# First attention, output projection, gate/up, down and qkv in one block, with the output weights over the heads' dead buffers

**Profiler page.** One profiled execution on the slowest core, in us unless ns is written; L12 is line 12 of the kernel. 1 busy time (PEld: TensorE's weight loads), 2 busy tenths in 40 slices (PEclk: granted clock), 3 DMA queues, 4 the chain that ended last, 5 costly groups with the idle time before them and its releaser, 6 DMA issues. The chain is left out here.

```text
span 3450.2 us, 51832 instructions
## 1 busy us (share of the span) xinstructions
PE 3095.8 (90%) x18400; PEld 2498.6 (72%) x18400; DVE 2157.2 (63%) x5395; ACT 1601.0 (46%) x2567; POOL 68.6 (2%) x122
## 2 busy tenths in 40 slices
PE   5999999979798899979969999999797989998798
PEld 4999999977687444458769999999676864443587
DVE  4677777766665677462647777777665657774625
ACT  3555555543223466642235555555432234666422
POOL 0000000000000110000000000000000001000000
PEclk9999999989899699989979999999898996999899
DMA  1000000011321000022200000000113210000221
GB/s 52 19 19 18 18 18 18 10 31 64 95 82 46 1 1 1 1 86 70 87 25 19 19 19 19 19 19 10 54 42 104 83 36 1 1 1 1 93 70 52
DMA packets 119047, 122.84 MB, mean 36 GB/s; under 512 B 24641, under 2 KB 82753, under 8 KB 118849
## 3 DMA queue, kind: packets, MB, share of 16 engines
q1 hardware_dynamic: 118848, 120.39, 11.8%
HBM read 103.59 MB, written 16.78 MB: 35 GB/s over the span
## 5 line engine op out<-in xcount | busy, mean ns | idle before, releaser
L652 PE MATMUL heads0b_fill<-heads0b_w,xT_hi 128*128 128x384 f32 x1024 | 266.1, 340 | 14.4 <-DVE heads0b_w L846 14.4
L652 PE MATMUL heads0a_fill<-heads0a_w,xT_hi 128*128 128x384 f32 x1024 | 266.1, 340 | 6.4 <-DVE heads0a_w L846 6.4
L689 PEld LDWEIGHTS heads0a_agg_ps<-heads0a_vn,heads0a_attn 128*128 128x128 f32 x2048 | 245.4, 192 | 12.6 <-DVE heads0a_attn L888 1.9
L689 PEld LDWEIGHTS heads0b_agg_ps<-heads0b_vn,heads0b_attn 128*128 128x128 f32 x2048 | 245.4, 192 | 12.6 <-DVE heads0b_attn L888 1.9
L689 PE MATMUL heads0a_agg_ps<-heads0a_vn,heads0a_attn 128*128 128x128 f32 x2048 | 246.6, 275 | 2.2 <-ACT heads0a_agg L780 1.2
L689 PE MATMUL heads0b_agg_ps<-heads0b_vn,heads0b_attn 128*128 128x128 f32 x2048 | 246.6, 275 | 2.3 <-ACT heads0b_agg L780 1.2
L888 DVE TENSOR_TENSOR heads0b_attn<-heads0b_aff 128x1024 f32<-128x1024 f32 x128 | 156.7, 1225 | 137.8 <-PE heads0b_agg_ps L689 73.5
L888 DVE TENSOR_TENSOR heads0a_attn<-heads0a_aff 128x1024 f32<-128x1024 f32 x128 | 156.7, 1225 | 126.1 <-PE heads0a_agg_ps L689 74.3
L1588 ACT ACTIVATE heads1a_ex<-heads1a_p 128x512 f32<-128x512 f32 (+3 forms) x384 | 167.7, 493 | 77.2 <-PE heads1a_p L1523 75.4
L1588 ACT ACTIVATE heads1b_ex<-heads1b_p 128x512 f32<-128x512 f32 (+3 forms) x384 | 167.7, 493 | 77.0 <-PE heads1b_p L1523 75.4
L652 PEld LDWEIGHTS heads0b_fill<-heads0b_w,xT_hi 128*128 128x128 f32 x1024 | 184.7, 190 | 16.0 <-DVE heads0b_w L846 14.6
(11 more groups left out here) (482 smaller groups left out, 6966.6 us busy)
## 6 DMA issues: line engine op xcount, KB each, us to landing
held_w_raw<-in_Wkv SPq DMA_DIRECT2D x32, 384.0 KB, 4.1
held_w_raw<-in_Wqg SPq DMA_DIRECT2D x32, 256.0 KB, 3.5
gu0a_raw_gu<-in_gu_words SPq DMA_DIRECT2D x11, 512.0 KB, 4.8
gu0b_raw_gu<-in_gu_words SPq DMA_DIRECT2D x11, 512.0 KB, 4.7
held_w_raw<-in_Wqg SPq DMA_DIRECT2D x32, 128.0 KB, 2.3
out0a_wraw<-in_Wo SPq DMA_DIRECT2D x16, 256.0 KB, 2.7
out0b_wraw<-in_Wo SPq DMA_DIRECT2D x16, 256.0 KB, 3.1
gu0a_sc_gu<-in_gu_scales SPq DMA_DIRECT2D x11, 256.0 KB, 4.6
```

The lines of the kernel that those rows point to most:

```text
L652: mm = pe.matmul(out, xT[x][:, k, j * P:(j + 1) * P], w[y][:, k, :], start=(k == 0 and (x, y) == PAIRS[0]), stop=(k == KD - 1 and (x, y) = ...
L689: mm = pe.matmul(agg_ps[:, t, :], attn[j % 2][:, t * P:(t + 1) * P], vn[e][:, j, :], start=(j == 0 and t % HALF == 0), stop=(j == NT - 1), ...
```

**Starting point.**

| what | value |
|---|---|
| time before, median of 3 runs | 3452.12 us (3451.38 to 3456.49) |
| the profiled execution's own time | 3451.98 us |
| its span in the profile | 3450.2 us |
| PE busy | 3095.8 us, 90% |
| PEld busy | 2498.6 us, 72% |
| DVE busy | 2157.2 us, 63% |
| ACT busy | 1601.0 us, 46% |
| POOL busy | 68.6 us, 2% |
| mean granted TensorE clock | 0.944 of full speed |

**Task.**

```python
x = x + ln(L0_attn(ln(x)))      # 16 heads, DK 64, DV 128
x = x + ln(L0_ffn(ln(x)))       # fp4 weights, inner width 1408, silu(gate) * up, rms norm behind down
x = x + ln(L1_attn(ln(x)))      # 32 query heads, 8 groups, causal
x = x + ln(L1_ffn(ln(x)))       # ternary weights, inner width 1408

def L0_attn(tokens):
    queries, keys, values = (l2norm(t) for t in ...)
    sim = einsum('bhid,bhjd->bhij', queries, keys)
    attn = square(relu(1.0 - r * (1.0 - sim)))
    aggr = einsum('bhij,bhjd->bhid', attn, values)
    out = tanh_norm(aggr) * tanh(silu(gates)) * exp(ls_hws)
    return out.reshape(B, N, H * DV) @ Wo      # 2048 -> 512
```

**Modification.** The stages heads0, out0 and ffn0 become one block of one stage (`layer0`), with no barrier between them, and with buffers that lie over each other.

- The output weights are loaded during the last two turns of the heads, into buffers of the heads that are dead by then. ScalarE splits them (`wo_hi`) between the steps of the last turn, GpSimd makes the rest (16 subtractions of 128x512), in place over the raw weights.
- `oT` is laid out by token tile first. The sum over the 16 heads is cut into pieces 0 to 7, 8 to 14 and 15 instead of two halves. TensorE runs pieces 0 to 14 of token tile 0 right behind the last aggregation, then the transposes of head 15, then pieces 0 to 14 of tile 1, then piece 15 of both; from tile 2 on the order is the old one.
- The first two gate/up pieces are loaded, decoded and split while out0's token tiles 5 and 6 run, and the first gate/up products stand between its last transposes, as in ffn1.
- PSUM buffers are shared: out0 and down take those of the similarities, gate/up and qkv those of the projections and the aggregation.

```diff
-def layer0_heads(nc, st, K, Wqg, Wkv):
+def layer0_heads(nc, st, mem, K, Wqg, Wkv, fill_ps, sim_ps, agg_ps, wo, out0):
...
+        sp.wait_ge(s_wlo, H0)
+        for k in range(3):
+            wo.load(sp, k)
+        sp.wait_ge(s_fill, fill_base(H0 - 2, True) + NT)
+        for k in range(3, 9):
+            wo.load(sp, k)
+        sp.wait_ge(s_vn, H0)
+        for k in range(9, H0):
+            wo.load(sp, k)
...
+        def wo_hi(j):
+            if j == 1:
+                act.wait_ge(s_vn, H0)
+                act.wait_ge(s_core, NT * (H0 - 1) + 2)
+            if j == 6:
+                act.wait_ge(s_o, H0 - 1)
+            for k in ((), (0, 1, 2), (3, 4, 5), (6, 7, 8), (9, 10, 11), (12, 13), (14, 15), ())[j]:
+                wo.split_hi(act, k)
...
+                if not after:
+                    wo_hi(j)
+                    if j == 6:
+                        out0.split_hi(act, 0, 0)
+                    if j == 7:
+                        out0.split_hi(act, 0, 1)
...
+        sums_out(H0 - 1)
+        norm_tanh(H0 - 1)
+        out0.split_hi(act, 1, 0)
+        out0.split_hi(act, 1, 1)
+        read_out(H0 - 1, fill_base(H0 - 1, True) + OUT)
+        out0.split_hi(act, 0, 2)
+        out0.split_hi(act, 1, 2)
...
+    def gpsimd(pool):
+        for k in range(H0):
+            wo.split_lo(pool, k)
...
+        out_norm(H0 - 1)
+        out_gate(H0 - 1, 1)
+        out0.split_lo(dve, 1, 0)
+        out0.split_lo(dve, 1, 1)
+        out0.split_lo(dve, 0, 2)
+        out0.split_lo(dve, 1, 2)
...
@@ finish_tokens, tensor @@
+        if between:
+            for c in range(CH - 1):
+                product(0, c)
+            between(pe)
+            for c in range(CH - 1):
+                product(1, c)
+            product(0, CH - 1)
+            product(1, CH - 1)
         for t in range(NT):
-            products(t)
+            if t >= lead or lead == 1:
+                for c in range(CH):
+                    product(t, c)
             if more and t >= 2:
                 transposes(t - 2)
             extra.tensor(pe, t)
...
@@ class GateUpAhead(Extra) @@
     def vector(self, dve, t):
-        if t == 1:
+        if t == self.first:
+            self.gu.decode(dve, 0)
             self.gu.lo_gu(dve, 0)
-        if t == 4:
+        if t == self.second:
+            self.gu.decode(dve, 1)
             self.gu.lo_gu(dve, 1)
         if t == NT:
             self.gu.product(dve, 0)
...
+class OutWeights:
+    def load(self, sp, k):
+        sp.dma_start(self.raw[:, k, :], self.src[:, k, :]).then_inc(self.s_raw[k], 16)
+
+    def split_hi(self, act, k):
+        act.wait_ge(self.s_raw[k], 16)
+        act.activation(self.w[0][:, k, :], self.raw[:, k, :], ACT.Copy).then_inc(self.s_hi, 1)
+
+    def split_lo(self, pool, k):
+        pool.wait_ge(self.s_hi, k + 1)
+        pool.tensor_tensor(self.w[1][:, k, :], self.raw[:, k, :], self.w[0][:, k, :].bitcast(F32), ALU.subtract).then_inc(self.s_lo, 1)
...
+                out0 = finish_tokens(out_st, None, K, tile_of(x0, b), tile_of(mid[0], b), kc=H0, src=K["oT"], w=(wo_hi, wo_lo),
+                                     y_ps=y_ps, tr_ps=tr_ps, bufs=(lhs, x_sb, new_sb, hat_sb, u_sb), chunks=((0, 8), (8, 15), (15, 16)),
+                                     w_ready=wo.ready, src_ready=lambda act, t, c: heads.out_ready(act, c),
+                                     between=lambda pe: heads.transposes_last(pe),
+                                     extra=GateUpAhead(gu, 5, 6, lambda sp: sp.wait_ge(out0.s_lhs_lo, out0.order.index((4, 2)) + 1)))
...
                     @block.tensor
                     def _(pe):
+                        heads.tensor(pe)
                         out0.tensor(pe)
+                        gu.tensor(pe, begun=2)
+                        down.tensor(pe)
```

More of the change, by code:

```diff
@@ L366, in tensor, with product @@
     def tensor(pe):
[L367 to L380, removed]
+        def product(t, c):
+            a, b = chunks[c]
+            pe.wait_ge(s_lhs_lo, nth[t, c] + 1)
+            if c == 0 and t >= 2:
+                pe.wait_ge(s_u, t - 1)
+            for k in range(a, b):
+                if t == 0 and weights:
+                    weights.ready(pe, k)
+                if t == 0 and w_ready:
+                    w_ready(pe, k)
+                for i, j in PAIRS:
+                    mm = pe.matmul(y_ps[t % 2][:], part_of(t, c)[i][:, k - a, :], w[j][:, k, :],
+                                   start=(k == 0 and (i, j) == PAIRS[0]), stop=(k == kc - 1 and (i, j) == PAIRS[-1]))
+            mm.then_inc(s_mm, 1)
         def transposes(t):
@@ L433, in scalar @@
             weights.split_hi(act)
-        split_hi(act, 1, 0)
+        if lead == 1:
+            split_hi(act, 1, 0)
         for t in range(NT):
             p = t % 2
-            if t < NT - 1:
-                split_hi(act, t + 1, 1)
+            if lead <= t + 1 < NT:
+                for c in range(1, CH):
+                    split_hi(act, t + 1, c)
             if more and t >= 2:
@@ L501, in vector @@
             weights.split_lo(dve)
-        split_lo(dve, 1, 0)
+        if lead == 1:
+            split_lo(dve, 1, 0)
         if y_scale is not None:
@@ L506, in vector @@
             p = t % 2
-            if t < NT - 1:
-                split_lo(dve, t + 1, 1)
+            if lead <= t + 1 < NT:
+                for c in range(1, CH):
+                    split_lo(dve, t + 1, c)
             dve.wait_ge(s_load[p], 16 * (t // 2) + 16)
@@ L579, in layer0_heads @@
     W3 = 2 * HW
[L580 to L583, removed]
+    w_raw = mem.sb("w_raw", [P, KD, W3])
+    w = [mem.sb(f"w{i}", [P, KD, W3], F32R) for i in range(2)]
+    qkvg = mem.sb("qkvg", [P, NT, W3])
+    sq = mem.sb("sq", [P, HALF, 4, DK])
+    qkn = mem.sb("qkn", [P, HALF, 2, DK])
+    qks = mem.sb("qks", [P, NT, 2, 3, DK], F32R)
+    vn, gate, q_hl, q_lh = [None, None], [None, None], [None, None], [None, None]
+    vn[0] = mem.sb("vn0", [P, NT, DV])
+    q_hl[0], q_lh[0] = mem.sb("q_hl0", [P, N], F32R), mem.sb("q_lh0", [P, N], F32R)
+    gate[0] = mem.sb("gate0", [P, NT, DV])
+    assert mem.at == 2 * H0 * D
+    vn[1], gate[1] = mem.sb("vn1", [P, NT, DV]), mem.sb("gate1", [P, NT, DV])
+    q_hl[1], q_lh[1] = mem.sb("q_hl1", [P, N], F32R), mem.sb("q_lh1", [P, N], F32R)
+    k_hl = mem.sb("k_hl", [P, N], F32R)
+    aff = [mem.sb(f"aff{i}", [P, N]) for i in range(2)]
+    attn = [mem.sb(f"attn{i}", [P, N]) for i in range(2)]
+    agg = mem.sb("agg", [P, NT, DV])
+    osc = mem.sb("osc", [P, NT, DV])
     ss = st.sb("ss", [P, HALF, 4])
@@ new lines, in sync @@
+    def sync(sp):
+        sp.sem_inc(s_wraw, 48)
+        with sp.Fori(1, H0) as n:
+            sp.wait_ge(s_wlo, n)
+            for dst, source in head_weights(w_raw, Wqg, Wkv, n):
+                sp.dma_start(dst, source).then_inc(s_wraw, 16)
+        sp.wait_ge(s_wlo, H0)
[7 more added lines that the diff above has]
+            wo.load(sp, k)
+        sp.wait_ge(s_core, NT * H0 + 2)
@@ new lines, in tensor, with project, transposes_qk, transposes_out @@
+    def tensor(pe):
+        pe.sem_inc(s_core, 2)
+        def project(n, j, base):
+            if j == 0:
+                pe.wait_ge(s_wlo, n + 1)
+            pe.wait_ge(s_free, base + j + 1)
+            out = fill_ps[j % 2][:, 0:W3]
+            for k in range(KD):
+                for x, y in PAIRS:
+                    mm = pe.matmul(out, xT[x][:, k, j * P:(j + 1) * P], w[y][:, k, :],
+                                   start=(k == 0 and (x, y) == PAIRS[0]), stop=(k == KD - 1 and (x, y) == PAIRS[-1]))
+            mm.then_inc(s_fill, 1)
+        def transposes_qk(n, half, base):
+            pe.wait_ge(s_qks, 2 * n + half + 1)
+            for f in range(3):
+                pe.wait_ge(s_free, base + f + 1)
+                for t in range(HALF):
+                    src = qks[:, half * HALF + t, f // 2, f % 2:f % 2 + 2, :]
+                    tr = pe.transpose(fill_ps[(half + f) % 2][:, t * P:(t + 1) * P].bitcast(F32R), src, ident_r[:])
+                tr.then_inc(s_fill, 1)
+        def transposes_out(n, base):
+            pe.wait_ge(s_o, n + 1)
+            for f in range(2):
+                pe.wait_ge(s_free, base + f + 1)
+                for t in range(HALF):
+                    tr = pe.transpose(fill_ps[f][:, t * P:(t + 1) * P], osc[:, f * HALF + t, :], ident[:])
+                tr.then_inc(s_fill, 1)
+        def similar(n, e, j):
+            pe.wait_ge(s_aff, NT * n + j + 1)
+            for c in range(2):
+                out, cols = sim_ps[j % 2][:, c * 512:(c + 1) * 512], slice(c * 512, (c + 1) * 512)
+                pe.matmul(out, k_hl[:, j * P:(j + 1) * P], q_hl[e][:, cols], start=True, stop=False)
+                mm = pe.matmul(out, k_hl[:, j * P:(j + 1) * P], q_lh[e][:, cols], start=False, stop=True)
+            mm.then_inc(s_sim, 1)
+        def aggregate(n, e, j):
+            if j == 0:
+                pe.wait_ge(s_agg, n + 1)
+                pe.wait_ge(s_vn, n + 1)
```

(283 more changed lines are left out.)

498 lines of the change are left out of this document (113 added, 385 removed).

**Estimate beforehand.** TensorE was taken as the bound, idle only at the seams. Removing these would save 46 us per batch; 12 us come back, 34 us stay, 68 us over two batches: 3384 us, range 3364 to 3414 us.

**After the run.** New time over old: 0.9876, so faster.

| | before | after |
|---|---|---|
| median of the runs | 3454.3 us (4 runs) | 3412.43 us (4 runs, 3407.64 to 3417.19) |
| ratio to before, 95% interval | | 0.9876 (0.9854 to 0.9898) |
| span of the profiled execution | 3450.2 us | 3406.1 us |
| mean granted clock | 0.944 | 0.948 |

A forecast was written before the change was run, and what follows sets the result against it.

The forecast's parts named there:

- Second seam: Between output projection and down projection: waits of 7.5 and 14.4 us go, less what late norms cost; 15 us per batch.
- 3 us at the low clock: Start of gate/up: TensorE runs slower behind a pause, estimated at as much as the 3 us seen in out0.
- late norms behind the decoding: Decodings at token tiles 5 and 6 delay norms of tiles 6 and 7: 8 us wait, 2 us low clock back.
- First seam: From the heads' last turn through out0: waits of 8.8 and 9.2 us go; about 19 us net per batch.
- the wait for head 15: Ahead of out0: TensorE's 8.8 us wait for head 15's gated output, to be covered by products of tiles 0 and 1.
- the wait for the split weights: Ahead of out0: TensorE's 9.2 us wait for split output weights, to be covered by 21 us of products with the 8.8 us.
- The 16 subtractions on GpSimd: In the heads' last turn: 1.28 us each, 20 us in all, so the weights should be ready in time.
- The 2 us that the sum set aside for the splits on ScalarE: In the heads' last turn: weight splits between its steps give back perhaps 2 us per batch.
- 34 us were forecast: Net gain per batch over all the seams: 46 us saved less 12 us that come back.
- 68 us were forecast: Net gain over both batches, 34 us in each, giving a kernel time of 3384 us.
- The rival named for a slower end: Output weights: GpSimd takes some 5 us a subtraction, TensorE waits about 50 us per batch, 3460 us; slower had chance 0.03.
- the gross 46 us per batch: All seams between heads, out0 and gate/up: 39.9 us of waits plus 3 us low clock at each of two seams.

**Why the prediction held, and which of its terms missed.**

The forecast was 3384 us with a range of 3364 to 3414 us; the measured 3412.43 us lies at its upper edge, and two of the four runs, at 3417 us, lay above it. That the median fell inside is luck in part, as the terms below show. The direction was right, and so was the bound: TensorE stood still only at the seams, and the time came from there. The main cause of the gain is the work on gate/up moved into the output projection: with that alone put back behind the projection, in the same single block, the stretch up to the down projection took 140.0 us instead of 124.1 us, so it is worth 15.9 us in the second batch, and the kernel lost more than half of its gain (0.9945 of before instead of 0.9876).

- **Second seam, from the last product of the output projection to the down projection, said to give 15 us per batch.** The sum had 21.9 us of waits and 3 us at the low clock, less 10 us for late norms behind the decoding. It gave 22.7 us. The late norms cost little: TensorE waited 2.8 us in all where 8 us were allowed, and its granted clock was 1.00 over the stretch, so no time at the low clock came back either. Of the 22.7 us, 6.8 were left with the work on gate/up put back behind the projection; they belong to the rest of the change, the single block and its shared buffers.

- **First seam, from the last turn of the heads through the output projection, said to give about 19 us per batch net.** This is the step that failed. The products of tiles 0 and 1 were taken to cover the wait for head 15 and the wait for the split weights whole. It gave 6.7 us: 9.0 us in the projection, less 2.3 us in the last turn. The wait for the weights did go, but that for head 15 fell only from 8.8 to 4.3 us, and a wait of 4.6 us in front of tile 2 came new. Two causes, each measured alone:
  - The 16 subtractions on GpSimd were priced by their own time and asked only whether they would be ready. They were ready, though one came every 1.78 us and not every 1.28; no product waited for weights. What was missed is that VectorE is held up while they run: operations of 0.17 us took 1.2 us each, a square of 128x1024 up to 2.29 us instead of 1.22, and the norm of head 15 came late enough for a wait of 4.3 us. With the subtractions cut to 8 columns (the rests of the weights left out of the result) the last turn went from 23.9 back to 21.6 us, the projection from 105.5 to 98.0 us, and the kernel to 0.9815 of before. The Trainium skill says in "SBUF — State Buffer", section "Who interferes with whom", that a VectorE instruction with two inputs in SBUF contends with a GpSimd instruction that reads SBUF, that the port pair they share is an exclusive lock for which the order of issue decides who blocks, and that `tensor_reduce` on this chip never contends. The trace agrees, with 1.20 to 1.22 us for each held operation of two inputs on 8 elements per partition, 0.17 us for the same behind the last subtraction, and 1.22 us for the reduction both with and without GpSimd at work. The 2 us that the sum set aside for the splits on ScalarE look like the 2.3 us of the longer turn, but by luck: with the subtractions cut, ScalarE still did all its splits and the turn was back at its old length.
  - With piece 15, the products of head 15, of both tiles at the end, tile 0 was complete only three products, about 0.7 us, before tile 1. The sum had no term for this. Tile 0's norm then stood uncovered in front of tile 2, whose sums use the same buffer and whose split stands behind that norm on VectorE: 4.6 us of wait and 48 products in 13.93 instead of 11.2 us. With tile 0's piece 15 run between the first two pieces of tile 1, the projection took 98.0 us instead of 105.5 us and the kernel 0.9828 of before.

  Each of the two is worth 7.5 us of the projection. Both together were not run; that their gains add up isn't shown.

- **A seam left out of the sum.** The first wait of the second attention grew from 7.7 to 11.4 us, and the stretch up to that attention by 3.8 us per batch. Clearing 41 semaphores inside the block and not at its end brought the wait to 9.1 us and the stretch down by 2.4 us, so 2.4 us are that; the other 1.4 us are open.

In sum, in the second batch: 22.7 + 9.0 - 2.3 - 3.8 = 25.6 us, where 34 us were forecast. Over both batches the second attention of the second one began 48.5 us sooner where 68 us were forecast, and that attention, whose work the change leaves alone, ran 4.4 us longer than before in these two traces. A miss of 8 us on one side hid behind one of 12 us on the other, so the range held for a sum whose two largest terms were both off. The rival named for a slower end, GpSimd too slow to keep TensorE fed, had the engine right and the victim wrong: not TensorE waited for GpSimd, but VectorE. Its time of 3460 us was also added up wrong: it sets 50 us of wait against the gross 46 us per batch, while the forecast's own 34 us net would have made it 3384 + 100 = 3484 us.

**What to carry to other kernels.**

Work put on an idle GpSimd isn't free while VectorE runs a chain of short dependent operations: count how many of them fall into its time, each at about the length of one GpSimd instruction (here 1.2 us in place of 0.17), not only whether GpSimd is done in time. When partial sums of several tiles are run ahead in alternating buffers, finish the first tile early enough that its read-out is covered by the products of the next. And when stages are merged, look at the seam behind the merged block as well: the clean-up of all of them may meet there.

**What the runs showed of the hardware.**

- GpSimd and VectorE held each other up: 16 subtractions of 128x512 took 28.4 us beside a busy VectorE (one every 1.78 us; 1.28 us for one in the second attention), and VectorE's operations of 8 elements per partition went from 0.17 to 1.20 us until the very end of the last subtraction.
- A pause cost more than its length: the 48 products behind the pause of 4.64 us took 13.93 us, against 11.18 us further on, and the granted clock was 0.83 over the 20 us that hold them, against 1.00 over the next 20 us. Behind a pause of 2.07 us at the seam to gate/up it stayed at 1.00.
- The same work of the second attention took 347 to 374 us in the second batch of six traces. In the stretch of 50 us that begins some 50 us into it the granted clock was 1.00 in the quickest and 0.77 in the slowest. The spread, 27 us, is more than half of the change's gain.
